# Gaussian group weights: three steps on three tiles, all queries loaded first, half of the parts stored at half time

**Profiler page.** The page is one execution under the profiler, slowest core; times in us unless marked ns, Lnnn a source line. Parts: engine busy times, 40 slices in busy tenths (PEclk is TensorE's granted clock), DMA queues, the critical chain, the costliest instruction groups (busy, mean ns, idle before and its releaser), DMA issues. The chain is left out here.

```text
span 9629.7 us, 129203 instructions
## 1 busy us (share of the span) xinstructions
PE 7630.2 (79%) x40308; PEld 3437.7 (36%) x40308; DVE 6886.6 (72%) x13906; ACT 4607.3 (48%) x9120; POOL 1692.9 (18%) x1484
## 2 busy tenths in 40 slices
PE   4956777777584899999999999833665699999994
PEld 2522333333343233333333333311344344444442
DVE  3868999995343688888888888668422466666662
ACT  0264333333122788888888888410247232222230
POOL 0005777774131000000000000031234000000000
PEclk9968999999785699999999999967765899999996
DMA  4146666663363011111111110231632443444425
GB/s 165 45 159 206 195 192 196 193 189 117 132 227 99 10 30 30 30 30 30 30 30 30 30 30 17 79 128 68 239 76 53 92 90 70 86 87 80 79 48 181
DMA packets 427135, 939.58 MB, mean 98 GB/s; under 512 B 140029, under 2 KB 263861, under 8 KB 397688
## 3 DMA queue, kind: packets, MB, share of 16 engines
q1 hardware_dynamic: 421400, 925.71, 33.6%
q10 hardware_dynamic: 5184, 7.08, 0.2%
HBM read 679.86 MB, written 252.72 MB: 97 GB/s over the span
## 5 line engine op out<-in xcount | busy, mean ns | idle before, releaser
L2351 DVE TENSOR_REDUCE at_nmax<-at_ps 128x1 f32<-128x464 f32 (+1 forms) x2160 | 1370.3, 634 | 317.4 <-PE at_ps L2175 306.7
L2280 ACT ACTIVATE at_junk<-at_ps,at_nmax 128x464 bf16<-128x464 f32 (+1 forms) x2160 | 1393.5, 645 | 375.6 <-DVE at_nmax L2351 346.4
L2325 DVE SCALAR_TENSOR_TENSOR at_w<-at_ps,at_e 128x464 f32<-128x464 f32 (+1 forms) x2160 | 1351.4, 627 | 22.1 <-PE at_ps L2175 21.6
L2276 ACT ACTIVATE at_e<-at_ps 128x464 f32<-128x464 f32 (+1 forms) x2160 | 1180.1, 546 | 119.6 <-PE at_ps L2175 116.7
L2709 ACT ACTIVATE at_w<-at_ps 128x768 f32<-128x768 f32 x648 | 525.0, 810 | 1342.3 <-PE at_ps L2638 1342.2
L799 POOL TENSOR_TENSOR ss_read<-ss_state,ss_cb 128x768 f32<-128x768 f32 x576 | 1041.7, 1809 | 147.4 <-DVE ss_state L926 110.0
L2746 DVE TENSOR_REDUCE at_nmax<-at_ps 128x1 f32<-128x384 f32 x1296 | 682.4, 553 | 398.2 <-PE at_ps L2612 340.0
L871 ACT ACTIVATE ss_ps<-ss_dt,ss_a_rate 128x768 f32<-128x768 f32 x576 | 521.3, 905 | 916.7 <-DVE ss_state L926 912.0
L2175 PE MATMUL at_ps<-at_ka,at_qa 96*128 96x464 bf16 (+1 forms) x2160 | 807.1, 374 | 110.0 <-ACT at_junk L2280 57.4
L834 PE MATMUL ss_ps<-ss_read,ss_idn 128*128 128x512 f32 (+1 forms) x2304 | 840.6, 489 | 34.2 <-POOL ss_read L799 34.2
L2175 PE MATMUL at_ps<-at_qa,at_ka 99*128 99x464 bf16 (+1 forms) x2160 | 787.2, 364 | 50.5 <-ACT at_e L2276 41.9
(11 more groups left out here) (214 smaller groups left out, 11544.4 us busy)
## 6 DMA issues: line engine op xcount, KB each, us to landing
ss_cb<-c_rows SPq DMA_DIRECT2D x1152, 192.0 KB, 3.4
split<-ps_p SPq DMA_DIRECT2D x72, 576.0 KB, 6.1
gn_x<-x SPq DMA_DIRECT2D x12, 2304.0 KB, 18.9
plain<-ps_y SPq DMA_DIRECT2D x24, 1152.0 KB, 4.2
at_rel<-rel_h SPq DMA_DIRECT2D x108, 216.0 KB
xn<-gn_x SPq DMA_DIRECT2D x9, 2304.0 KB, 9.6
at_xs<-split SPq DMA_DIRECT2D x36, 576.0 KB
at_xs<-split SPq DMA_DIRECT2D x36, 432.0 KB
```

Source lines behind the costliest of these rows:

```text
L2276: act.activation(e[:, (NC * (tb + k) + c) % EB, 0:chunks[c][1]], bank(SCORE_B, tb + k, c), ACT.Exp).then_inc(s_keys_exped, 1)
L2280: act.activation(junk[:, (NC * (ta + k) + c) % NA, 0:chunks[c][1]], bank(SCORE_A, ta + k, c), ACT.Exp, bias=nmax[:, ta + k, c:c + 1], accu ...
L2325: dve.scalar_tensor_tensor(w[:, t % WB, part(c)], bank(GATE, t, c), 1.0, e[:, (NC * t + c) % EB, 0:chunks[c][1]], ALU.mult, ALU.mult, accu ...
L2351: dve.tensor_reduce(nmax[:, ta + k, c:c + 1], bank(SCORE_A, ta + k, c), AX.X, ALU.max, negate=True).then_inc(s_max_taken, 1)
```

**Old kernel.**

| what | value |
|---|---|
| time, median of 3 runs | 9641.07 us (9631.21 to 9641.46) |
| profiled execution: time / span | 9631.45 us / 9629.7 us |
| granted TensorE clock, mean | 0.900 |
| stage `group_weights`: first DMA issue to first load of the next stage | 2916.1 to 3092.6 us, 176 us |
| busy from 2926 to 3061 us (135 us): PE, DVE, ACT, POOL | 68.0, 73.6, 44.7, 22.1 us |
| granted TensorE clock from 2926 to 3061 us | 0.50 |
| loads `xn<-gn_x`, 2304 KB each, issue to landing (median) | 9.6 us |

**Reference program.**

```python
gp = gp_w.reshape(NUM_HEADS, GP_NUM, HEAD_DIM)
t = jax.nn.softplus(t_param)[0]
gw = jax.nn.softmax(jnp.einsum('bhnd,hmd->bhnm', q, gp) / t, axis=-1)
group_weight = jnp.einsum('bhnm,bhkm->bhnk', gw, gw)   # used later
attn = attn * group_weight
```

**Change tried.** All queries (2 x 3 x 128 x 2304) are loaded to SBUF in six loads, issued at once. The loops of two tiles per turn become straight-line code. Logits have three PSUM buffers instead of two, and sums, reciprocals and remainders two instead of one. In step n, VectorE works on tiles n + 2 (maximum, shift), n + 1 (sum, inverse, weights) and n (remainder), with the operations of the three interleaved. ScalarE does the first part of tile n, the exponential of tile n + 2 and the second part of tile n; TensorE transposes tile n and makes the logits of tile n + 3. The parts of batch 0 are stored when tile 17 is finished, those of batch 1 at the end.

```diff
-        qs = ph.sb("qs", [128, 2, CT, 128])
+        qs = ph.sb("qs", [128, CT, B, L])
-        rest = ph.sb("rest", [HP, 2, 128])
+        rest = ph.sb("rest", [HP, 2, 2, 128])
-        ps = [ph.psum(f"ps{r}", [128, NH1, GP]) for r in range(2)]
+        ps = [ph.psum(f"ps{r}", [128, NH1, GP]) for r in range(3)]
...
-                def body(n, i, r):
-                    sp.wait_ge(s_log, n + 1)
-                    sp.dma_start(qs[:, r, :, :], q_v[n // QT, n % QT]).then_inc(s_q[r], 16)
-                pairs(sp, N, body)
-                sp.wait_ge(s_p2, N + 1)
-                for a in range(3):
-                    for f in range(2):
-                        sp.dma_start(out_v[a, f], p[a][:, f, :].rearrange("p (b n) -> p b n", b=B)).then_inc(s_out, 16)
+                for b in range(B):
+                    for i in range(CT):
+                        part = slice(i * L // CT, (i + 1) * L // CT)
+                        sp.dma_start(qs[:, :, b, part], q_v[b, i]).then_inc(s_q[CT * b + i], 16)
+                for b in range(B):
+                    sp.wait_ge(s_p2, QT * (b + 1))
+                    for a in range(3):
+                        for f in range(2):
+                            sp.dma_start(out_v[a, f, b], p[a][:, f, b * L:(b + 1) * L]).then_inc(s_out, 16)
...
-                staggered(pe, logits, turn)
+                for n in range(3):
+                    logits(n)
+                for n in range(N):
+                    turn(n)
+                    if n + 3 < N:
+                        logits(n + 3)
...
-                staggered(dve, front, back)
+                for n in range(-2, N):
+                    if n + 2 < N:
+                        largest(n + 2)
+                    if 0 <= n + 1 < N:
+                        total(n + 1)
+                    if n + 2 < N:
+                        shift(n + 2)
+                    if 0 <= n + 1 < N:
+                        invert(n + 1)
+                    if n >= 0:
+                        remainder(n)
+                    if 0 <= n + 1 < N:
+                        weigh(n + 1)
...
-                staggered(act, front, back)
+                for n in range(-2, N):
+                    if n >= 0:
+                        act.wait_ge(s_turn, n + 1)
+                        act.activation(at(0, n), pt[n % 2][0:HP, :, :], ACT.Copy).then_inc(s_p0, 1)
+                    if n + 2 < N:
+                        expo(n + 2)
+                    if n >= 0:
+                        act.wait_ge(s_rest, n + 1)
+                        act.activation(at(1, n), rest[:, n % 2, :, :], ACT.Copy).then_inc(s_p1, 1)
```

More of the change, by code:

```diff
@@ L1693, in group_weights @@
         e = ph.sb("e", [128, 2, NH1, GP])
-        s = ph.sb("s", [128, NH1])
-        r_s = ph.sb("r_s", [128, NH1])
+        s = ph.sb("s", [128, 2, NH1])
+        r_s = ph.sb("r_s", [128, 2, NH1])
         g = ph.sb("g", [128, 2, NH1, GP])
-        rest = ph.sb("rest", [HP, 2, 128])
+        rest = ph.sb("rest", [HP, 2, 2, 128])
         p = [ph.sb(f"p{a}", [HP, 2, T], BF16) for a in range(3)]
-        ps = [ph.psum(f"ps{r}", [128, NH1, GP]) for r in range(2)]
+        ps = [ph.psum(f"ps{r}", [128, NH1, GP]) for r in range(3)]
         pt = [ph.psum(f"pt{r}", [128, 2, 128]) for r in range(2)]
@@ L1703, in group_weights @@
                                 "part2").split())
-        s_q = [ph.sem(f"q{r}") for r in range(2)]
+        s_q = [ph.sem(f"q{i}") for i in range(B * CT)]
         s_out = ph.sem("out")
-        q_v = q.rearrange("(b c p) (t w) -> b t p c w", b=B, p=128, w=128)
-        out_v = parts.rearrange("a (b f p) n -> a f p b n", b=B, f=2)
+        q_v = q.rearrange("(b c p) (i n) -> b i p c n", b=B, p=128, i=CT)
+        out_v = parts.rearrange("a (b f p) n -> a f b p n", b=B, f=2)
         def at(a, n):
             return p[a][:, :, :].rearrange("p f (n w) -> p f n w", w=128)[:, :, n, :]
[L1712 to L1722, removed]
         with nc.Block() as block:
@@ L1742, in _ @@
-                sp.wait_ge(s_out, 96)
+                for b in range(B):
[7 more added lines that the diff above has]
+                            sp.dma_start(out_v[a, f, b], p[a][:, f, b * L:(b + 1) * L]).then_inc(s_out, 16)
@@ L1744, in _, with logits @@
+                sp.wait_ge(s_out, 96 * B)
             @block.tensor
             def _(pe):
-                pe.sem_inc(s_log, 2)
                 pe.wait_ge(s_c, 48)
-                def logits(n, i, r):
-                    pe.wait_ge(s_q[r], 16 * i + 16)
-                    pe.wait_ge(s_d, n + 1)
+                def logits(n):
+                    b, t = n // QT, n % QT
+                    if n % (QT // CT) == 0:
+                        pe.wait_ge(s_q[n // (QT // CT)], 16)
+                    if n >= 3:
+                        pe.wait_ge(s_d, n - 2)
@@ L1753, in logits, with turn @@
                     for c in range(CT):
-                        last = pe.matmul(ps[r][:, 4 * c:4 * c + 4, :], qs[:, r, c, :], gp[:, c, :],
+                        last = pe.matmul(ps[n % 3][:, 4 * c:4 * c + 4, :], qs[:, c, b, t * 128:(t + 1) * 128], gp[:, c, :],
                                          start=True, stop=True, skip_group_check=True)
                     last.then_inc(s_log, 1)
-                def turn(n, i, r):
+                def turn(n):
                     pe.wait_ge(s_g, n + 1)
-                    pe.wait_ge(s_rest, n + 1)
+                    if n >= 2:
+                        pe.wait_ge(s_rest, n - 1)
@@ L1763, in turn @@
                     for f in range(2):
-                        last = pe.transpose(pt[r][0:HP, f, :], g[:, r, f * NH1 // 2:(f + 1) * NH1 // 2, :]
+                        last = pe.transpose(pt[n % 2][0:HP, f, :], g[:, n % 2, f * NH1 // 2:(f + 1) * NH1 // 2, :]
                                             .rearrange("p h m -> p (h m)"), idn[:, :])
                     last.then_inc(s_turn, 1)
-                staggered(pe, logits, turn)
+                for n in range(3):
+                    logits(n)
@@ L1772, in _ @@
                 chain = [0]
-                dve.sem_inc(s_d, 2)
-                dve.sem_inc(s_rest, 2)
                 def link(ins):
@@ L1791, in _, with largest, shift @@
                 dve.reciprocal(rt[:, :], dt[:, :]).then_inc(s_t, 1)
-                def front(n, i, r):
-                    dve.wait_ge(s_log, n + 3)
-                    dve.tensor_reduce(top[:, r, :], ps[r][:, :, :], AX.X, ALU.max).then_inc(s_top, 1)
+                def largest(n):
+                    dve.wait_ge(s_log, n + 1)
+                    dve.tensor_reduce(top[:, n % 2, :], ps[n % 3][:, :, :], AX.X, ALU.max).then_inc(s_top, 1)
+                def shift(n):
                     dve.wait_ge(s_top, n + 1)
-                    dve.tensor_tensor(d[:, r, :, :], ps[r][:, :, :],
-                                      top[:, r, :].unsqueeze(2).to_broadcast([128, NH1, GP]),
+                    dve.tensor_tensor(d[:, n % 2, :, :], ps[n % 3][:, :, :],
+                                      top[:, n % 2, :].unsqueeze(2).to_broadcast([128, NH1, GP]),
@@ L1799, in front, with total, invert @@
                                       ALU.subtract).then_inc(s_d, 1)
-                def back(n, i, r):
+                def total(n):
                     dve.wait_ge(s_e, n + 1)
-                    dve.tensor_reduce(s[:, :], e[:, r, :, :], AX.X, ALU.add).then_inc(s_s, 1)
+                    dve.tensor_reduce(s[:, n % 2, :], e[:, n % 2, :, :], AX.X, ALU.add).then_inc(s_s, 1)
+                def invert(n):
                     dve.wait_ge(s_s, n + 1)
-                    dve.reciprocal(r_s[:, :], s[:, :]).then_inc(s_rs, 1)
+                    dve.reciprocal(r_s[:, n % 2, :], s[:, n % 2, :]).then_inc(s_rs, 1)
@@ L1806, in back, with weigh, remainder @@
+                def weigh(n):
                     dve.wait_ge(s_rs, n + 1)
-                    dve.tensor_tensor(g[:, r, :, :], e[:, r, :, :],
-                                      r_s[:, :].unsqueeze(2).to_broadcast([128, NH1, GP]), ALU.mult).then_inc(s_g, 1)
+                    dve.tensor_tensor(g[:, n % 2, :, :], e[:, n % 2, :, :],
+                                      r_s[:, n % 2, :].unsqueeze(2).to_broadcast([128, NH1, GP]), ALU.mult).then_inc(s_g, 1)
+                def remainder(n):
@@ L1810, in back @@
                     dve.wait_ge(s_p0, n + 1)
-                    dve.wait_ge(s_p2, n + 1)
-                    dve.tensor_tensor(rest[:, :, :], pt[r][0:HP, :, :], at(0, n), ALU.subtract).then_inc(s_rest, 1)
-                staggered(dve, front, back)
+                    if n >= 2:
+                        dve.wait_ge(s_p2, n - 1)
+                    dve.tensor_tensor(rest[:, n % 2, :, :], pt[n % 2][0:HP, :, :], at(0, n), ALU.subtract).then_inc(s_rest, 1)
+                for n in range(-2, N):
[11 more added lines that the diff above has]
+                        weigh(n + 1)
@@ L1825, in _, with expo @@
                 act.wait_ge(s_t, 1)
[L1827 to L1835, removed]
```

(14 more changed lines are left out.)

**After the run.** Change in run time: -0.86%.

The changed kernel takes 9553.74 us (median of 4 runs, 9546.38 to 9563.84) against 9638.03 us before (median of 4, 9631.21 to 9641.46). The ratio is 0.9914 with a 95% interval of 0.9897 to 0.9931.

What follows compares the result with a forecast made beforehand. The prediction took the remaining ring of 2.13 us, rounded to 2.2 us per tile, as the bound. Tiles -60, stores -9 and start +2 gave -67 us, so about 9574 us, with 9558 to 9592 us for 8 in 10.

Steps and rivals of the forecast that it cites:

- the ring weights, transposes, first part, remainder, next weights: In each tile: weights to remainder 1.79 us plus remainder to next weights 0.34 us, 2.13 us, taken as 2.2 us.
- the limits of VectorE: VectorE per tile: five wide operations at about 0.32 us and a short reciprocal, about 1.8 us.
- TensorE (put at 1.88 us): TensorE per tile at granted 0.50: 0.47 us from transposes to logits and 1.41 us for the logits.
- the gain of the tiles: Over the stage's tiles: 3.90 us falls to 2.2 us each, 35 x 1.7 = 60 us saved.
- The early stores: At the stage's end: half the bytes leave at half time, far from the loads, saving about 9 us.
- 5 of the 24 us: Between the last stores and the next stage: some 5 us are latency and barrier, the rest transfer.
- The late start: At the stage's start: the first load is 1.2 MB, takes 5 us, and delays the first reduction about 2 us.
- The way to slower: Straight-line code of 36 tiles fetched too slowly: 4.8 us per tile, about 9665 us; slower by over 0.2% had chance 0.02.
- a shorter ring if the clock rose: In the tiles: the ring takes less than 2.13 us if the clock rises with a busier TensorE; no size given.

**Why the prediction held in its direction and missed in its size.**

**The main cause.** The kernel became faster because VectorE no longer stands still while the weights of a tile are transposed and their first part is written. Before, it was idle there for 49.7 us in 36 tiles, about 1.4 us each; with the new order it works on other tiles in that time. A tile takes 1.94 us instead of 3.90 us, which saves 69.5 us in all, and this idle time is the largest part of it: with the remainder put back right behind its own tile's weights, and all else of the change kept, a tile took 3.11 us and the stage 42 us more. Some 24 us come from the interleaved operations and from logits that are made further ahead, and under 4 us from straight-line code, which alone shortened the old stage by 3.7 us. With the new order and its buffers but the old stores, in loops, the stage was still 63.8 us shorter than before. The early store of half the parts adds 11 us: with all stores put back to the end the stage took 108.2 us instead of 96.9 us. The first large load takes back 1.3 us; with loads tile by tile the first weights came 11.9 us into the stage, as before the change (11.75 us), instead of 13.0 us. In sum the stage shrank by 79.2 us; the other stages did not change (9453.6 and 9454.7 us).

**The mechanism was right.** The forecast named the ring weights, transposes, first part, remainder, next weights as what would be left to set the pace, above the limits of VectorE (put at 1.8 us) and TensorE (put at 1.88 us). With that ring broken, by putting the weights ahead of the remainder, the period went from 1.94 to 1.86 us, VectorE's own sequence (1.85 us). So neither engine was at a limit of its own in the changed kernel. Its ring was: from the transposes to the first part and from there to the remainder it took 0.72 and 0.42 us, the same as in the run with the remainder put back, where VectorE stands idle for that result. A way through the logits and the maximum takes nearly as long (3.87 us for two tiles) and was shortened by the same exchange, so that run alone would not name the ring.

**The step that failed** is the size of this ring: "The ring that remains, weights to remainder 1.79 us and remainder to the next weights 0.34 us, gives 2.13 us", then taken as 2.2 us. It measured 1.59 + 0.34 = 1.93 us. The 1.79 us was read from the body of a loop, and the changed code has no loop. The same order, put into a loop for the middle 24 tiles, showed 2.13 us per tile in the loop and 1.92 us in the written-out tiles. Two hops, the times from the start of one operation to the start of the one that it releases, make the difference: transposes to first part 0.82 against 0.72 us, first part to remainder 0.52 against 0.41 us. The forecast put the gain of the tiles at 60 us, and it was 69.5 us; about 7 us of the gap are these hops, the rest is the step from 2.13 to 2.2 us. The number could have been had beforehand. The last two tiles of the old kernel stand outside its loop; its timeline there shows the short hops, 0.72 and 0.42 us:

```profile
3062.82 0.68 PE L1764 MATMUL gw_pt<-gw_idn,gw_g 128*120 128x128 f32 x2 [1.96 <-DVE gw_g L1807]
3063.54 0.38 ACT L1833 ACTIVATE gw_p<-gw_pt 120x256 bf16<-120x256 f32 x1 [1.26 <-PE gw_pt L1764]
3063.96 0.42 DVE L1813 TENSOR_TENSOR gw_rest<-gw_pt,gw_p 120x256 f32<-120x256 f32 x1 [1.19 <-ACT gw_p L1833]
```

**The smaller terms.** The early stores were put at 9 us and gave 11 us (27.2 us from the last weights to the next stage before, 16.2 us now, 27.3 us with the stores put back to the end). The forecast counted 5 of the 24 us behind the stores as time that does not go with the bytes. No row showed these 5 us; as half the bytes took 11 us of 24.0 us away, it is an estimated 24.0 - 2 x 11.0 = 2 us. The late start was put at 2 us and cost 1.3 us. The proper sum is -69.5 - 11.0 + 1.3 = -79.2 us, where the forecast had -67 us.

**The rest of the miss.** From the 9641 us that the forecast started at, 79 us less would be 9562 us, inside the range given. The measured 9553.74 us is 8 us below that. No stage of the trace accounts for these 8 us: the same old kernel measured 9618 to 9641 us over its runs, and its later median of 9629.83 us makes the difference 76 us. The two profiled executions differ by 78.1 us. The starting value lay at the upper end of its own spread.

**The way to slower** that was named, straight-line code fetched more slowly than it is used, did not show, and its 4.8 us per tile came from no row. Straight-line code alone shortened the old stage by 3.7 us, and written-out tiles ran faster than those of a loop (1.92 against 2.13 us).

**The clock.** The forecast allowed for a shorter ring if the clock rose with a busier TensorE. It did not rise: the granted clock stayed at 0.50 (1.2 GHz) over the 66 us in which TensorE was recorded as busy for 62.8 us. The Trainium skill's "TensorE: Matmul & The Clock Gate" (Part 1) gives a busy TensorE the 2.4 GHz state. Taken by the busy time that the profile records, this stage would have come to it, and the trace does not agree.

**What to carry to other kernels.**

Where an engine stands still in the middle of a tile because the tile goes out to other engines and comes back, move what follows the return one step later and fill the gap with other tiles; then add up the ring that is left, since it set the new period here, and the busy shares did not show it. Take the hops of that ring from code of the form that the new kernel will have: a hop from inside a loop is not the hop of straight-line code, and tiles peeled off a loop show the difference for nothing. When the gain lies in one stage between barriers, compare that stage in the traces; the whole time of a 9.6 ms kernel carried run-to-run differences of 10 to 24 us.

**What the hardware showed that was not expected.**

An instruction with an address from the loop counter starts about 0.1 us later after what releases it: 0.82 against 0.72 us for the first part and 0.52 against 0.41 us for the remainder, in one and the same run. That the address and not the loop as such is the cause is argued from which hops grew: the transposes, without such an address, came 0.45 us after the weights in a looped as in a written-out tile, though in the loop they too wait for a count that comes from the loop counter. In the first tile of each turn of the loop, every sixth, that hop was 0.53 us (2962.24 to 2962.77 us) and the one to the remainder 0.61 us; this stays unexplained.

VectorE starts an independent operation about 0.31 us after the one before, though each is shown as 0.39 to 0.41 us long, and one that needs the result of such an operation 0.43 to 0.45 us after (in the kernel before, the shift follows its maximum at 2986.14 after 2985.70). The Trainium skill's "VectorE: DVE Perf Modes" says in the section "The DRAIN you can't avoid" that the next operation waits until the pipe is empty, and that one that is not held starts earlier; the 0.31 us agree with the second part. Interleaving the operations of three tiles is how this kernel gets the shorter distance.

TensorE stayed at a granted clock of 0.50 through the whole stage, at a recorded busy share of 95% as well as of 50%, and in the run with the weights ahead of the remainder also in 30 us without a gap in its records.
